# Attention scores counted from the last key: 76 columns a head instead of 77, laid key by key in the bank

## The diff under test

Softmax does not change when the score of one key is taken from all scores of its head. So the last key of the context is subtracted from the 76 others before the keys are projected, and the score of the last key is always zero. The key fold, the folded keys and the score matmuls then have 76 columns a head. The scores lie key by key in a bank: all heads of key 0, then of key 1, with the zeros of the last key behind them, set once by one memset over the four score banks. The maximum and the exponentials read a head's 77 scores with a step of 6 (or 4) elements. The two heads of a folded pair are neighbours in `a_split`, so the copies and subtractions of the fold write runs of two f16 elements. The attention and the probabilities keep 77 columns, with the heads in the order of before.

```diff
+    JS = J - 1
+    HS = HEADS * JS
+    BS = B * JS
...
-        a_split = [fold_area[:, k * A_WORDS:(k + 1) * A_WORDS].bitcast(F16).rearrange("p (s b n) -> p s b n", s=2, b=B) for k in range(KT)]
+        a_split = [fold_area[:, k * A_WORDS:k * A_WORDS + B * HS].bitcast(F16).rearrange("p (s b n) -> p s b n", s=2, b=B) for k in range(KT)]
...
         def s_bank(m, k):
             h0, h1 = BANKS[k]
-            return banks[:, (3 * m + k) % S_BANKS, 0:(h1 - h0) * J]
+            return banks[:, (3 * m + k) % S_BANKS, HB * JS - (h1 - h0) * JS:HB * JS]
+
+        def s_heads(m, k):
+            h0, h1 = BANKS[k]
+            cols = banks[:, (3 * m + k) % S_BANKS, HB * JS - (h1 - h0) * JS:HB * JS + h1 - h0]
+            return cols.rearrange("p (j h) -> p h j", h=h1 - h0)
...
         def pair_banks(first):
-            return banks[:, first:first + 2, 0:BJ].rearrange("p e (b j) -> p e b j", b=B)
+            return banks[:, first:first + 2, 0:BS].rearrange("p e (b j) -> p b j e", b=B)
...
+        def place_of_head(n):
+            return n // 4 * 4 + n // 2 % 2 + n % 2 * 2
...
         def pair_of_heads(k, s, h):
-            four, a = h // 2, h % 2
-            cols = a_split[k][:, s, :, 4 * four * J:4 * (four + 1) * J].rearrange("p b (e r j) -> p e b r j", e=2, r=2)
-            return cols[:, :, :, a, :]
+            n = [h0 <= 2 * h < h1 for h0, h1 in BANKS].index(True)
+            h0, h1 = BANKS[n]
+            cols = a_split[k][:, s, :, h0 * JS:h1 * JS].rearrange("p b (j r e) -> p r b j e", r=(h1 - h0) // 2, e=2)
+            return cols[:, h - h0 // 2]
...
+            for b in range(B):                     # GpSimd
+                keys = ctxT[:, :, b * J:(b + 1) * J]
+                pool.wait_ge(ctxT_copied, b + 1)
+                nc.gpsimd.tensor_tensor(ctxT_from_last[:, :, b * JS:(b + 1) * JS], keys[:, :, 0:JS], keys[:, :, JS:J].to_broadcast([P, CT, JS]),
+                                        ALU.subtract).then_inc(ctxT_shifted, 1)
...
-                    nc.scalar.activation(probs_of(h, h + 1), s_bank(m, k)[:, (h - h0) * J:(h - h0 + 1) * J], ACT.Exp,
-                                         bias=nmx[:, h:h + 1], scale=exp_scale, accum_out=sums[:, h:h + 1]).then_inc(exp_done, 1)
+                    place = place_of_head(h)
+                    nc.scalar.activation(probs_of(place, place + 1), s_heads(m, k)[:, h - h0, :], ACT.Exp,
+                                         bias=nmx[:, h:h + 1], scale=exp_scale, accum_out=sums[:, place:place + 1]).then_inc(exp_done, 1)
...
+                if (kind, n) == (KEY, UNITS - 3):  # VectorE
+                    assert all(pair_of(KEY, v) >= S_BANKS for v in (UNITS - 2, UNITS - 1))
+                    dve.wait_ge(k_staged, key_staged_before(UNITS))
+                    dve.wait_ge(a_lo, key_highs_after(UNITS - 3))
+                    nc.vector.memset(banks[:, 0:S_BANKS, HB * JS:HB * J], 0.0).then_inc(last_zeroed, 1)
...
-                nc.vector.reduce_max(mx[:, h0:h1], by_head(s_bank(m, k)), AX.X).then_inc(mx_ready, 1)
+                nc.vector.reduce_max(mx[:, h0:h1], s_heads(m, k), AX.X).then_inc(mx_ready, 1)
...
-                    nc.tensor.matmul(banks[:, pair_of(KEY, v) + e, 0:BJ], wqT[rows, h, k * P:(k + 1) * P], kT[rows, h, :],
+                    nc.tensor.matmul(banks[:, pair_of(KEY, v) + e, 0:BS], wqT[rows, h, k * P:(k + 1) * P], kT[rows, h, :],
...
-                needed = UNITS - HP + (3, 5, 7)[n]
+                needed = UNITS - HP + (2, 5, 7)[n]
...
+                    if is_tile(o, m, 0) and n == 0:
+                        pe.wait_ge(last_zeroed, 1)
...
-                                            lambda s: a_split[k][:, s, m % B, h0 * J:h1 * J], k == LAST_FOLDED[0], k == LAST_FOLDED[-1])
+                                            lambda s: a_split[k][:, s, m % B, h0 * JS:h1 * JS], k == LAST_FOLDED[0], k == LAST_FOLDED[-1])
```

More of the change, by code:

```diff
@@ L93, in flamingo_layer @@
         ctxT = c.take(CT * BJ).rearrange("p (k n) -> p k n", k=CT)
+        ctxT_from_last = c.take(CT * BS).rearrange("p (k n) -> p k n", k=CT)
         assert c.at <= 3 * A_WORDS
@@ L153, in flamingo_layer @@
         c.at = folds
-        kT = c.take(HP * BJ).rearrange("p (h n) -> p h n", h=HP)
+        kT = c.take(HP * BS).rearrange("p (h n) -> p h n", h=HP)
         wqT = c.take(HP * D).rearrange("p (h n) -> p h n", h=HP)
-        k_stage = [c.take(2 * BJ).rearrange("p (e n) -> p e n", e=2),
-                   at(D + HP * BJ, 2 * BJ).rearrange("p (e n) -> p e n", e=2)]
-        assert c.at <= x2T_at and D + HP * BJ + 2 * BJ <= RING * D
+        k_stage = [c.take(2 * BS).rearrange("p (e n) -> p e n", e=2),
+                   at(D + HP * BJ, 2 * BS).rearrange("p (e n) -> p e n", e=2)]
+        assert c.at <= x2T_at and D + HP * BJ + 2 * BS <= RING * D
         free = x2T_at + KT * D
@@ L204, in flamingo_layer @@
             sem("ident_zero"), sem("ident_ready"), sem("floor_set"), sem("consts_set"), sem("pads_set"))
-        ctxT_done, ctxT_copied = sem("ctxT_done"), sem("ctxT_copied")
+        ctxT_done, ctxT_copied, ctxT_shifted = sem("ctxT_done"), sem("ctxT_copied"), sem("ctxT_shifted")
         v_done, v_copied, v_scaled, v_scaled_end = sem("v_done"), sem("v_copied"), sem("v_scaled"), sem("v_scaled_end")
@@ L231, in flamingo_layer @@
         s_done, mx_ready, nmx_ready, exp_done = sem("s_done"), sem("mx_ready"), sem("nmx_ready"), sem("exp_done")
+        last_zeroed = sem("last_zeroed")
         rsum_ready, p_ready, p_hi, p_lo, pT_turned, pad_zeroed = (
@@ L393, in pair_banks @@
         def pair_banks(first):
-            return banks[:, first:first + 2, 0:BJ].rearrange("p e (b j) -> p e b j", b=B)
+            return banks[:, first:first + 2, 0:BS].rearrange("p e (b j) -> p b j e", b=B)
         def pair_of_stage(stage):
-            return stage.rearrange("p e (b j) -> p e b j", b=B)
+            return stage.rearrange("p e (b j) -> p b j e", b=B)
+        def place_of_head(n):
+            return n // 4 * 4 + n // 2 % 2 + n % 2 * 2
         def pair_of_heads(k, s, h):
-            four, a = h // 2, h % 2
-            cols = a_split[k][:, s, :, 4 * four * J:4 * (four + 1) * J].rearrange("p b (e r j) -> p e b r j", e=2, r=2)
-            return cols[:, :, :, a, :]
+            n = [h0 <= 2 * h < h1 for h0, h1 in BANKS].index(True)
+            h0, h1 = BANKS[n]
+            cols = a_split[k][:, s, :, h0 * JS:h1 * JS].rearrange("p b (j r e) -> p r b j e", r=(h1 - h0) // 2, e=2)
+            return cols[:, h - h0 // 2]
         def value_chunks(n, s):
@@ L777, in copy_k @@
                 nc.scalar.copy(kT[:, 2 * n:2 * n + 2, :],
-                               banks[:, pair_of(PROJECT, n):pair_of(PROJECT, n) + 2, 0:BJ]).then_inc(k_copied, 1)
+                               banks[:, pair_of(PROJECT, n):pair_of(PROJECT, n) + 2, 0:BS]).then_inc(k_copied, 1)
             copy_k(0)
@@ L821, in key_high @@
                         act.wait_ge(k_stage_lo, n - 1)
-                    nc.scalar.copy(k_stage[n % 2], banks[:, first:first + 2, 0:BJ]).then_inc(k_staged, 1)
+                    nc.scalar.copy(k_stage[n % 2], banks[:, first:first + 2, 0:BS]).then_inc(k_staged, 1)
                 else:
@@ L1390, in keys_of @@
             def keys_of(h):
+                if h == 0:
+                    pe.wait_ge(ctxT_shifted, B)
                 if h % (HP // 2) == 0:
@@ L1394, in keys_of @@
                 for k in range(CT):
-                    mm = nc.tensor.matmul(banks[:, pair_of(PROJECT, h // 2) + h % 2, 0:BJ], wk_raw[:, k, h * P:(h + 1) * P], ctxT[:, k, :],
+                    mm = nc.tensor.matmul(banks[:, pair_of(PROJECT, h // 2) + h % 2, 0:BS], wk_raw[:, k, h * P:(h + 1) * P], ctxT_from_last[:, k, :],
                                           start=k == 0, stop=k == CT - 1)
```

## The computation

```python
q = split_heads(layernorm(x) @ Wq)            # 16 heads of 64
k = split_heads(ctx @ Wk); v = split_heads(ctx @ Wv)   # 77 keys
sim = einsum('bhid,bhjd->bhij', q, k) * 64 ** -0.5
attn = softmax(sim, axis=-1)
x = x + tanh(g_xattn) * (merge(einsum('bhij,bhjd->bhid', attn, v)) @ Wo + bo)
idx = argmax(log_softmax(logits) + gumbel)
x = x + tanh(g_ffn) * (layernorm(x) @ W[idx] + b[idx])
```

## Where the time went without the edit

| what | value |
|---|---|
| time, median of 3 runs | 1053.37 us (1049.84 to 1053.71) |
| profiled execution's own time | 1052.05 us |
| its span | 1050.3 us |
| PE busy | 1035.0 us (99%) |
| DVE busy | 851.7 us (81%) |
| ACT busy | 744.7 us (71%) |
| POOL busy | 438.8 us (42%) |
| granted TensorE clock | 0.998 |
| chain that ended last | PE 92%, DVE 4%, ACT 2% |

### Its profile

One profiled execution on the slowest core, in us unless ns is written; L12 is line 12 of the kernel. 1 busy time (PEld: TensorE's weight loads), 2 busy tenths in 40 slices (PEclk: granted clock), 3 DMA queues, 4 the chain that ended last, 5 costly groups with the idle time before them and its releaser, 6 DMA issues.

```text
span 1050.3 us, 21821 instructions
## 1 busy us (share of the span) xinstructions
PE 1035.0 (99%) x6065; PEld 588.1 (56%) x6065; DVE 851.7 (81%) x1800; ACT 744.7 (71%) x2712; POOL 438.8 (42%) x635
## 2 busy tenths in 40 slices
PE   9998899999999999999999999999999999999998
PEld 7634455555555555555555555555555555555555
DVE  4877988888888887888888887888888887888876
ACT  3578887766776677767776677767776676767762
POOL 0575344444433343444433443444433443444322
PEclk9999999999999999999999999999999999999999
DMA  8414466655666656655666656655666656655656
GB/s 312 104 26 107 95 128 133 137 115 117 127 136 135 135 128 134 136 119 110 131 137 135 135 123 139 136 115 110 132 138 137 136 121 135 135 114 113 132 115 141
DMA packets 383639, 135.02 MB, mean 129 GB/s; under 512 B 361728, under 2 KB 363316, under 8 KB 383540
## 3 DMA queue, kind: packets, MB, share of 16 engines
q1 hardware_dynamic: 383476, 134.09, 59.0%
q0 software_dynamic: 64, 0.00, 0.0%
HBM read 27.48 MB, written 16.78 MB: 42 GB/s over the span
## 4 chain that ended last, share of the span: by engine, by line
PE 92%; DVE 4%; ACT 2%; DMA 1%; SPq 1%; issue 1%; POOL 0%; DVEq 0%
PE banks L1356 83%; PE banks L1580 3%; PE banks L1459 1%; PE banks L1386 1%; PE banks L1395 1%; PE banks L1467 1%; ACT work L858 1%; DMA work<-work 1%; DVE vw_area L1062 1%; ACT vw_area L811 1%; PE banks L1448 1%; DVE work L1162 1%; DVE work L425 0%; DMA fold_area<-in_ctx 0%; DVE fold_area L1070 0%
## 5 line engine op out<-in xcount | busy, mean ns | idle before, releaser
L858 ACT ACTIVATE work<-banks,red,cst 128x77 f32<-128x77 f32 x1024 | 410.4, 431 | 89.1 <-DVE red L1153 89.1
L1356 PE MATMUL banks<-fold_area,work 128*128 128x462 f16 (+1 forms) x2304 | 410.6, 336 | 1.4 <-DMA work<-work 0.7
L1356 PE MATMUL banks<-vw_area,work 128*128 128x512 f16 x1674 | 373.1, 380 | 2.6 <-DMA work<-work 2.6
L1356 PEld LDWEIGHTS banks<-fold_area,work 128*128 128x128 f16 x2304 | 223.9, 97 | 176.2 <-DMA work<-work 1.2
L1356 PEld LDWEIGHTS banks<-vw_area,work 128*128 128x128 f16 x1674 | 164.1, 98 | 188.5 <-DMA work<-work 2.9
L425 DVE SCALAR_TENSOR_TENSOR work<-work 128x256 f16<-128x256 f32 (+3 forms) x444 | 240.1, 575 | 3.5 <-ACT work L881 3.0
L858 ACT ACTIVATION_READ_ACCUMULATOR work<-banks,red,cst 128x1 f32 x1024 | 225.7, 220 | 0.0
L1151 DVE TENSOR_REDUCE stats<-banks 128x6 f32<-128x462 f32 (+1 forms) x192 | 112.1, 584 | 109.2 <-PE banks L1356 108.7
L1356 PE MATMUL banks<-work 128*128 128x256 f16 x1302 | 162.4, 272 | 1.6 <-DVE work L1237 1.6
L1356 PEld LDWEIGHTS banks<-work 128*128 128x128 f16 x1302 | 126.7, 98 | 33.4 <-issue 1.3
L703 POOL TENSOR_TENSOR stats<-stats,cst 128x1 f32<-128x1 f32 x64 | 12.5, 196 | 284.7 <-DVE stats L1187 284.7
(11 more groups left out here) (145 smaller groups left out, 814.6 us busy)
## 6 DMA issues: line engine op xcount, KB each, us to landing
work<-in_x SPq DMA_DIRECT2D x64, 256.0 KB, 2.8
out<-work SPq DMA_DIRECT2D x63, 256.0 KB, 2.2
work<-work SPq DMA_TRANSPOSE x254, 3.0
fold_area<-in_L_xattn_Wo SPq DMA_DIRECT2D x4, 512.0 KB, 8.9
work<-in_L_ffn_W SPq DMA_DIRECT2D x2, 1024.0 KB, 6.9
fold_area<-in_L_xattn_Wq SPq DMA_DIRECT2D x2, 1024.0 KB, 12.3
fold_area<-in_L_xattn_Wk SPq DMA_DIRECT2D x2, 768.0 KB, 12.0
fold_area<-in_L_xattn_Wv SPq DMA_DIRECT2D x2, 384.0 KB, 6.2
```

Of the source, the lines that this page charges most:

```text
L858: nc.scalar.activation(probs_of(h, h + 1), s_bank(m, k)[:, (h - h0) * J:(h - h0 + 1) * J], ACT.Exp, bias=nmx[:, h:h + 1], scale=exp_scale, ...
L1356: mm = nc.tensor.matmul(ps, lhs(l), rhs(r), start=first and n == 0, stop=last and n == 2, skip_group_check=onto)
```

## Forecast, written ahead of the run

The prediction took TensorE to be the bound in the tiles. From 1053.4 us it took 5.3 for the score matmuls and added 0.2 for the added work: about 1048.2 us, given as about 1048, between 1043 and 1056.

## Measured

The kernel needs nearly the same time, 0.37% less.

| kernel | median | range |
|---|---|---|
| before, 7 runs | 1051.35 us | 1049.84 to 1053.71 |
| changed, 7 runs | 1048.36 us | 1046.73 to 1048.79 |

The ratio is 0.9963, with a 95% interval of 0.9950 to 0.9976: 3.9 us less, between 2.5 and 5.3. The profiled execution of the changed kernel took 1048.36 us, with a span of 1046.6 us and a granted clock of 0.998.

The account below looks back on a forecast made before the run.

Parts of the forecast that it names:

- The bound: In the tiles: TensorE busy for all 400 us from 500 to 900 us; one score-matmul column in 77 less saves 5.3 us.
- The stepped reads: Maxima and exponentials, reading with a step of 6 or 4, stay within some per cent of 584 ns and 431 ns.
- the way to the slower side: Key fold: pair writes and alternate bank reads add 18.5 us on two engines, perhaps 10 reaching the end; about 1058 us.
- all that the change adds: Four small GpSimd subtractions and one VectorE memset before the first scores: a few tenths of a us, 0.2 in the sum.
- the 0.3 us named for the key fold: The key fold also loses one column in 77 of its 21.8 us, saving 0.3 us at most.
- the 0.5% to which the prediction gave 0.38: Whole kernel: chance 0.38 of a time within 0.5%, 0.47 of faster by more, 0.15 of slower by more.

## Looking back

### Why the prediction was right, and which of its terms were off

**The main cause.** The time fell because each of the 64 tiles' 36 score matmuls streams fewer columns, 456 and 304 instead of 462 and 308, on an engine that never rests in the tiles. A tile's scores went from 6.26 to 6.17 us, and the 59 tiles from the fourth attention to the last but one, in which TensorE never waits, gave 4.99 us. With the columns alone put back (in all tiles but the first), and all else of the change kept, the kernel took 1053.07 us, a ratio of 1.0008 to the kernel before. With another column a head left out it took 1043.70 us, and the scores of a tile 6.09 us.

The traces, one of each kernel, give these stretches in us; an attention is the product of a tile's probabilities with the folded values:

| kernel | key fold's end to first attention | first to fourth | fourth to last but one, 59 tiles | to the last | to the end |
|---|---|---|---|---|---|
| before | 14.50 | 44.24 | 874.12 | 9.05 | 19.13 |
| changed | 15.77 | 44.77 | 869.13 | 9.91 | 18.56 |
| changed, columns put back | 15.75 | 44.79 | 873.85 | 9.05 | 18.72 |
| changed, one more column out | 15.75 | 43.50 | 864.41 | 11.50 | 18.55 |
| changed, a later unit for GpSimd | 15.19 | 44.63 | 869.14 | 10.03 | 18.58 |
| 76 columns, old order, output with gaps | 14.71 | 44.66 | 873.86 | 10.47 | 18.54 |
| 76 columns, old order, no gaps | 14.65 | 44.67 | 869.13 | 10.15 | 18.58 |

In the 59 tiles a column put back costs 4.72 us and a further one taken away brings 4.72 us, 80 ns a tile.

**The bound was read rightly.** The prediction took TensorE to be the bound, busy for all of the 400 us from 500 to 900 us, and put the saving at one column in 77 of the 410.6 us of score matmuls, 5.3 us. Their busy time fell to 405.3 us, by just that. One reading was loose: the 410.6 us are of the whole kernel, not of the stretch from 500 to 900 us, which changes nothing in the sum. The Trainium skill, "TensorE: Matmul & The Clock Gate", section "Back-to-back issue gap", gives N / 2.4 + 2.5 ns for an isolated matmul of N columns at the full clock, and says that in a stream with weight loads this is too high at large N, with 131 ns measured for 512 columns. For 24 matmuls of 456 and 12 of 304 the formula gives an estimate of 6.17 us, and 6.25 for 462 and 308. The trace, of a stream with weight loads, agrees with the formula and not with the lower figure: 6.17 and 6.26 us, and 27 matmuls of 512 columns in 5.83 us (1018.13 to 1023.96), 216 ns each.

**The stepped reads were judged rightly for two engines.** The prediction expected maxima and exponentials to keep their time with a step of 6 or 4 elements. A maximum took 584 ns before and after, an exponential 431 and 425 ns. In the fold, ScalarE's copy (688 and 693 ns) and VectorE's subtraction (795 and 785 ns) kept theirs too. So the way to the slower side that the prediction feared, copies and subtractions of the fold half as long again and 10 us lost by them, did not come.

**Missed: the price of the handover.** The sum had only 0.2 us for all that the change adds. From the end of the last key fold to the first attention it became 15.77 instead of 14.50 us, 1.27 more. The prediction looked at the copies of ScalarE and VectorE and left out the third engine of the fold: GpSimd, which splits every few units, became slower in the new order, 1793 instead of 1317 ns for a subtraction. Its last split ends 3.59 us after the key fold's last matmul instead of 1.75, and the first tile's scores wait 0.95 us for it. With the old order of heads and the memset kept, the subtraction took 1.35 us and the handover 14.65 to 14.71 us: about 1.1 us of the loss hangs on the order. Some 0.2 us is left for the memset: the first scores now wait 0.89 us for it after the last fold matmul, where they began after 0.67 us before. Giving GpSimd a later unit took its wait away but brought back only 0.58 us. There VectorE's subtraction for the second tile's rows, 0.69 us in the kernel before, took 1.65 us while GpSimd's ran, and held up the first maximum by about 0.7 us. So the slower GpSimd step can reach the path in two ways, by the wait for its result, as in the changed kernel, and by VectorE, as in this one.

**Missed: the ends of the pipeline.** The prediction let all 64 tiles gain. The first three and the last one did not: up to the fourth attention it became 0.53 us more, and 0.86 us more ahead of the last one, with 0.57 us less behind it. At the start the saved columns are not the cause, as with the columns put back this stretch took 44.79 us, and in the old order with gaps 44.66, against 44.24 before, while with one more column out it took 43.50. Each trace with the change in it shows a wait of 0.31 to 0.98 us for a DMA ahead of the third attention that the kernel before does not have; where it comes from stays open. Ahead of the last attention it looks as if the saved columns turn into waits for the DMA that turns the probabilities: with the columns put back TensorE did not wait there and the stretch took 9.05 us as before, in the three kernels with 76 columns in one run it took 9.91 to 10.15 us, and with one more column out 11.50. But the kernel with gaps, whose matmuls had saved nothing, also took 10.47 us, with a wait of 1.26 us, so this is not shown. The 0.57 us behind it are no gain of the columns either, for 0.41 of them were there with the columns put back.

**The size.** 5.1 us of gain were forecast, 5.3 for the score matmuls less 0.2 for what the change adds; the 0.3 us named for the key fold are not in that sum. The ratio says 3.9 (2.5 to 5.3), 0.4% faster, which lies within the 0.5% to which the prediction gave 0.38, less than the 0.47 for more than that. The forecast time of 1048.0 us lay 0.4 us from the measured one partly by luck, because the first three runs of the kernel before had a higher median, 1053.37 us, than all seven, 1051.35, and the sum started from it. Spans differ by some us before the tiles begin: in the profiled runs of kernels with the same fold the last key fold ended between 88.04 and 91.93 us, the latest where a wait of 2.4 us for the load of the context came first. So the 0.80 us that the changed kernel was ahead at that point is not a gain that its trace can prove. The key fold's own matmuls explain 0.2 us of it, busy for 21.6 instead of 21.8 us.

**What the key-by-key order is for.** It is not needed for the columns as such: with heads one after another and no gap, the kernel took 1047.77 us. But that kernel left the zeros out of the maxima and read a neighbour's score in their place in the exponentials. With a zero behind each head, the matmul wrote runs of 76 with a gap, and then the kernel took 1053.03 and 1052.32 us in two measurements, nothing gained. Key by key, all zeros lie behind the scores, the matmul writes one run, and the step is left to VectorE and ScalarE, whose maxima and exponentials it cost nothing.

### What to carry to other kernels

Where an engine is busy without a break, count what it streams: one column in 77 taken away was worth 80 to 85 ns in a tile of 14.8 us, and the profile's busy time told it beforehand. When a layout changes, price every engine that touches it, the one with little work too: here GpSimd, 42% busy, took back about a fifth of the gain (1.1 of some 5 us) at the one point where TensorE waits for it. Keep the output of a matmul in one run and let VectorE and ScalarE step. And do not count on the first and last tiles of a pipeline to gain what the others do.

### What the runs showed of the hardware that was not expected

- A gap in a matmul's output costs as much as a column. With 456 and 304 columns in runs of 76 with gaps the 59 tiles between the fourth attention and the last but one took 873.86 us, without gaps 869.13: 80 ns a tile for 24 x 6 + 12 x 4 = 192 runs, about 0.42 ns a run. The 192 columns put back cost 4.72 us over the same tiles, 80 ns a tile as well. The addressing of the input changed along with that of the output and was not tried apart. The Trainium skill, "SBUF — State Buffer", in the note on cachelines under "Door 1: The DMA port swizzle", says that any PSUM access that is not contiguous slows matmuls significantly. The runs agree on the direction, and put one gap after 76 columns at 1.3% of the score matmuls' time.
- GpSimd paid for reading two heads in turn (a step of 304 words of f32) and writing pairs of f16: 1793 instead of 1317 ns for a subtraction, 36% more, and 825 instead of 698 ns for a copy, 18% more. The Trainium skill, "GPSIMD Engine Reference", section "Performance pitfalls for Q7 kernels", puts a read from SBUF with a step over 8 bytes at some 50% more an element. The trace agrees on the direction, with less than that; reads and writes were not changed apart here.
- ScalarE and VectorE read f32 from PSUM with a step of 24 or 16 bytes at the speed of a run (exponentials 425 against 431 ns, maxima 584 ns both), and in turn from two banks too (copy 693 against 688 ns, subtraction 785 against 795).
- A subtraction of VectorE over 128x512 f32 from `work` took 0.69 us alone. Started while GpSimd's subtraction ran, it took 1.61 us and ended 0.54 us after it (92.59 and 92.05), and 1.65 us with an end 0.55 us after it (95.93 and 95.38) where GpSimd had the later unit. That looks as if VectorE waited for GpSimd to end and then did its own work; two engines on different work can hold each other up.
